# A fused two-layer perceiver block: GpSimd makes the query spreads of all units but the first, the first mixture's weights are all split within the first attention, and the value biases move behind the norm

## The chip, the cores and the metric

The program runs on all 8 cores of one Trainium2 chip, with the same instructions on each and its own eighth of the batch. Nothing passes between cores. The metric is the device time of the slowest core, in microseconds (us).

## The reference

Only the order of the blocks and what each holds matter here. `_layernorm` is a plain one without gain; every matrix is 128 wide except where shown.

```python
x = x + L0_xattn(ln(x), ctx)   # 16 heads of 8; 64 queries, 128 keys of each batch; out @ Wo.T + bo
x = x + L0_attn(ln(x))         # linear attention, residual, norm with g1/b1, gated FFN of 341, norm with g2/b2
x = x + L0_ffn(ln(x))          # router, 16 experts of 64, top 2, and a shared expert of 352
x = x + L1_xattn(ln(x), ctx)   # the same cross attention with a key mask
x = x + L1_attn(ln(x))         # softmax self attention on centred heads
x = x + L1_ffn(ln(x))          # router, 8 experts of 256, top 2, and a shared one
# cross attention:
score = einsum('bhqd,bhkd->bhqk', qh, kh) / sqrt(8)
out   = softmax(score) @ vh
```

## The kernel before

Each core has 8 batches of 64 tokens, 512 tokens in 4 tiles of 128 rows. Each engine runs one written-out instruction queue; semaphores alone tie them together.

**Cross attention** (`CrossAttention`) goes in 8 units, one batch each. A unit's queries have to be spread over the heads: `Spread.make` multiplies a 128x64 piece of Q by a head mask into a 128x512 buffer (line 318). ScalarE copies the spread to bf16 (`copy_queries`, L460), TensorE forms rough scores from the copy (L375, with the mask rows L380), VectorE takes their maxima (L500), TensorE forms the exact scores from the spread itself (L398), adds the maxima (L406), ScalarE takes the exponential (L472), and TensorE weighs the values (L418) and turns the outputs (L426). TensorE's queue of one unit is: turn the maxima of u (L434), scores of u, rough scores of u+1, weigh u-1, turn the outputs of u-2, take the maxima of u. ScalarE's queue of one unit is: copy of u+2, exponential of u, and then what `after_unit(u)` gives it. VectorE's queue ends a unit u that is even with the spread of u+2; GpSimd makes the spreads of 1, 3, 5 and 7. There are 8 buffers for 8 units.

**Weight splits.** The gated FFN and the two mixtures multiply in two fp32r halves, so each weight is split on the chip: ScalarE rounds it (`split_high`, L1449) and GpSimd subtracts (`split_low`, L1454). There are 5 splits for the gated FFN and the gates, then 6 parts of up to 128x768 for the first mixture and 9 for the second. `shared_out` deals the splits over the units of an attention. SyncE's queue loads the parts into a ring of 3 raw buffers, and the load of part k waits until the split of part k-3 is done.

**Other places.** After the first attention come its output projection, norm 1, the linear attention, norm 2, the gated FFN (`ffns[0]`, 3 blocks), norms 3 and 4, the first router and the first mixture. The keys and values of the second attention are projected between the gated FFN and norm 4; VectorE adds the bias to those values (`kv[1].vector_values`, L294) ahead of `norms[4].vector_apply` (L217). `keep_busy` (L133) issues TensorE matmuls whose results nobody reads; 3 of them stand ahead of each of the last two down projections of a `GatedFFN` (L974 to L976), and 17 ahead of norm 4's transposes (L225). In a `GatedFFN`, VectorE's `low` (L1066) subtracts the rounded hidden values that ScalarE's `high` (L1019) makes.

Of the kernel before, what the change touches and what calls it, by code (L numbers as in the profile page):

```python
# [20 lines left out]
ALU = mybir.AluOpType  # L21
# [23 lines left out]
L1_E, L1_F = 8, 256  # L45
PART, RING = 6, 3
DEFERRED = (2, 3)
M0_BLOCKS = L0_E * L0_F // P
# [251 lines left out]
class Spread:  # L300

    def __init__(self, core, source, base, slots, head_mask):

        self.source, self.slots, self.head_mask, self.base = source, slots, head_mask, base
        self.done, self.used = (core.sem("spread_even"), core.sem("spread_odd")), core.sem("spread_used")

# [3 lines left out]
    def make(self, eng, u):  # L312
        to, q = self.slot(u), self.source(u)
        mask = self.head_mask
        for at in range(1, len(q.shape) - 1):
            mask = mask.unsqueeze(at)
        after(eng, self.used, self.base + u + 1 - len(self.slots))
        eng.tensor_tensor(to, q.unsqueeze(len(q.shape) - 1).broadcast_to(to.shape),  # L318
                          mask.unsqueeze(len(q.shape)).broadcast_to(to.shape), ALU.mult).then_inc(self.done[u % 2], 1)

    def wait(self, eng, u):
        eng.wait_ge(self.done[u % 2], self.base // 2 + u // 2 + 1)


class CrossAttention:
# [7 lines left out]
    def __init__(self, core, n, kv, Q, con, den_eps=None, mask=None):  # L333
# [6 lines left out]
        self.buf = core.att  # L340
        self.spread = Spread(core, lambda u: Q[:, u * S:u * S + S], self.u0, core.shared.units, con["head_mask"])
        self.projected, self.q_ready = core.sem("q_projected"), core.sem("q_ready")
# [138 lines left out]

    def gpsimd(self, pool, after_unit):
        for u in range(B):
            if u == 0:
                self.spread_ahead(pool, 1)
                self.spread_ahead(pool, 3)
            if u % 2 == 1 and u + 4 < B:
                self.spread_ahead(pool, u + 4)
            if u > 0:
                after_unit(u - 1)  # L490
        after_unit(B - 1)

    def vector(self, dve, O, between=lambda: None, behind_first=lambda: None):
# [43 lines left out]
        for u in range(B):  # L537
            turned_maxima(u)
            if u == 0:
                behind_first()  # L540
            if u >= 3:
                outputs(u - 3)
            if u + 1 < B:
                maxima(u + 1)
            if u > 0:
                keep_outputs(u - 1)
            if u % 2 == 0 and u + 2 < B:
                self.spread_ahead(dve, u + 2)
        outputs(B - 3)
# [368 lines left out]
class GatedFFN:  # L918
# [3 lines left out]
    def __init__(self, core, n, f0, w0, blocks, X, combT=None, router=None, out_bias=None, out_scale=1.0, apart=0,  # L922
                 apart_to=None):


        self.apart, self.apart_to = apart, apart_to
        self.core, self.n, self.f0, self.blocks, self.X, self.combT = core, n, f0, blocks, X, combT
# [21 lines left out]
    def tensor(self, pe, bank_free, ident):  # L949
# [48 lines left out]
        pe.wait_ge(self.sg_ready, f0 + self.F - 1)  # L998
        for f in (self.F - 2, self.F - 1):
            c.keep_busy(pe, c.bank01[:, self.F % 2, :], 3)  # L1000
            down(f)
# [97 lines left out]
class SelfAttention:  # L1099
# [3 lines left out]
    def __init__(self, core, u0, norm, Y, V, con, O, x):  # L1103
# [3 lines left out]
        self.V = V[:, 0:T]  # L1107
        self.spread = Spread(core, lambda t: self.Y[:, :, S * t:S * t + S], u0, core.shared.tiles, con["head_mask"])
        self.Pr = core.shared.Pr
# [42 lines left out]
    def gpsimd(self, pool):  # L1152

        self.spread.wait(pool, 0)
        self.spread.wait(pool, 1)
        for t in range(2, T):
            pool.wait_ge(self.y_ready, t // 2 + 1)
            self.spread.make(pool, t)
# [146 lines left out]
def perceiver(nc, a, out):  # L1305
    with ExitStack() as stack:
# [101 lines left out]
        def moe_blocks(block_rows, spreads):  # L1408
# [12 lines left out]
        f1, f2 = len(la_blocks), len(la_blocks) + n0  # L1421
        ffns = [GatedFFN(core, 0, 0, 0, la_blocks, halves[0], out_bias=la_bd),
                GatedFFN(core, 1, f1, 0, m0_blocks[M0_BLOCKS:] + m0_blocks[0:M0_BLOCKS], halves[1], combT, routers[0],
# [62 lines left out]
        with nc.Block() as block:  # L1486
# [17 lines left out]
            def _(pool):  # L1504
# [8 lines left out]
                pool.tensor_copy(select_e[:, :], select[:, SELECT_MAX:]).then_inc(selected, 1)  # L1513
                split_after = shared_out(split_low, pool, 0, n_moe0 - DEFERRED[0], 2)
                loaded(pool, "small")

                def after_unit(u):
                    if u == 1:
                        for to, source in ((row_sel[:, :, :], select[:, SELECT_MAX:]),
                                           (max_own[:, :, :], select[:, PAIRS:SELECT_MAX])):  # L1520
                            pool.tensor_copy(to.rearrange("p f (e r) -> p (f e) r", e=2), cols(source, 2, P // 2))\
                                .then_inc(selected, 1)
# [17 lines left out]
                pool.tensor_tensor(x1[:, :, :], x1[:, :, :], cols(b1_all, 1, T), ALU.add).then_inc(x1_affine, 1)  # L1540
                for i in range(n_moe0 - DEFERRED[0], n_moe0):
                    split_low(pool, i)
                norms[3].gpsimd(pool)
# [15 lines left out]
                routers[1].gpsimd(pool, lambda eng: eng.wait_ge(routers[0].c_turned, 1))  # L1559
                att[1].gpsimd(pool, shared_out(split_low, pool, n_moe0, n_moe1 - DEFERRED[1]))  # L1560
                norms[6].gpsimd(pool)
                sa.gpsimd(pool)
                for i in range(n_moe1 - DEFERRED[1], n_moe1):
                    split_low(pool, i)
# [83 lines left out]
            def _(act):  # L1648
# [12 lines left out]
                kv[0].scalar_rounded_from_psum(act, 0)  # L1661
                split_after = shared_out(split_high, act, 0, n_moe0 - DEFERRED[0], 2)

# [7 lines left out]
                load_table(ACT.Silu)  # L1671
                for i in range(n_moe0 - DEFERRED[0], n_moe0):
                    split_high(act, i)

# [16 lines left out]
                for h in range(2):  # L1691
                    att[1].scalar_queries(act, bq[1], h)
                att[1].scalar(act, shared_out(split_high, act, n_moe0, n_moe1 - DEFERRED[1]))
                proj[1].scalar(act)
                sa.scalar_prepare(act)
                sa.scalar(act, lambda t: t < DEFERRED[1] and split_high(act, n_moe1 - DEFERRED[1] + t))
                halves_scalar(act, halves[2], norms[7])
# [4 lines left out]
            def _(dve):  # L1702
# [57 lines left out]
                for t in range(T):  # L1760
# [102 lines left out]
```

## Time and profile before

| what | value |
|---|---|
| median of 3 runs | 254.6 us (254.46 to 254.7) |
| the profiled execution's own time | 254.81 us |
| its span on the slowest core (core 4) | 252.9 us |
| spans of the 8 cores | 240.2 to 252.9 us |
| TensorE busy | 231.3 us, 91% of the span |
| VectorE, ScalarE, GpSimd busy | 164.0, 116.2, 74.7 us |
| share of the chain that ended last | TensorE 72%, VectorE 13%, ScalarE 6%, issue 4% |

The span runs from the first to the last instruction of one core; the time has some 1.9 us more around it. The rows name engines as PE (TensorE matmul), PEld (its weight load), DVE (VectorE), ACT (ScalarE), POOL (GpSimd), SP (SyncE). A busy TensorE here includes the matmuls of `keep_busy`.

### The profile page before, as it was taken

To read this page: it belongs to the slowest core of one execution; us is meant where nothing else is said; L and a number is where in the kernel's file an instruction comes from. 1 tells how busy PE (TensorE), PEld (TensorE's weight loads), DVE (VectorE), ACT (ScalarE), POOL (GpSimd) and SP (SyncE) were. 2 spreads that over 40 slices of the span, in tenths; PEclk is the share of its full clock that TensorE was granted. 3 is DMA by queue.
4 is the path that set the end of the run, shared out by engine and by line. 5 is a ranking of instruction groups with operands and counts; after the bars stand their busy time and mean duration, and the time that the engine had idled before them with its cause. 6 is when DMAs were issued, how large, how long until landed. Compare 5 with 4: busy or idle time off the path is not lost.

```text
span 252.9 us, 4448 instructions; the slowest of 8 cores (240.2 to 252.9 us)
## 1 busy us (share of the span) xinstructions
PE 231.3 (91%) x1638; PEld 148.3 (59%) x1638; DVE 164.0 (65%) x447; ACT 116.2 (46%) x211; POOL 74.7 (30%) x76
## 2 busy tenths in 40 slices
PE   8889999999999989999999999998785989999993
PEld 2566666564555557887445666654234456888861
DVE  2486775656375758767535476548766659888872
ACT  2424665247445155564441564542455155455541
POOL 3670335530572219020081242352552200000000
PEclk9988888888888888888888888889999799999997
DMA  6990002500031000000000024131000000000001
GB/s 142 263 254 16 4 0 71 161 0 3 0 87 39 1 3 0 0 0 3 0 1 0 3 63 127 48 92 49 3 0 4 0 3 0 0 0 3 0 1 41
DMA packets 5301, 9.39 MB, mean 37 GB/s; under 512 B 1184, under 2 KB 2592, under 8 KB 5280
## 3 DMA queue, kind: packets, MB, share of 16 engines
q1 hardware_dynamic: 4992, 9.05, 12.5%
q8 instruction: 13, 0.21, 0.3%
q10 hardware_dynamic: 288, 0.06, 0.1%
q14 instruction: 8, 0.07, 0.1%
HBM read 8.85 MB, written 0.26 MB: 36 GB/s over the span
## 4 chain that ended last, share of the span: by engine, by line
PE 72%; DVE 13%; ACT 6%; issue 4%; POOL 1%; DMA 1%; SPq 0%; DVEq 0%; ACTq 0%; POOLq 0%
PE bank L133 12%; PE bank L956 8%; PE bank L960 8%; PE bank L398 6%; PE bank L418 4%; PE bank L974 3%; PE bank L976 3%; PE bank L975 3%; PE bank L406 3%; PE bank L426 2%; PE bank L380 2%; DVE sa_mx L1258 2%; PE bank L375 2%; PE bank L967 2%; PE bank L256 2%
## 5 line engine op out<-in xcount | busy, mean ns | idle before, releaser
L133 PE MATMUL bank<-busy 128*128 128x512 bf16 x176 | 51.9, 438 | 1.9 <-POOL busy L1505 1.0
L1454 POOL TENSOR_TENSOR moe_l<-raw,moe_h 128x768 fp32r<-128x768 f32 (+1 forms) x15 | 26.8, 1792 | 32.7 <-ACT moe_h L1449 32.7
L133 PEld LDWEIGHTS bank<-busy 128*128 128x128 bf16 x176 | 18.4, 111 | 23.3 <-issue 18.1
L500 DVE TENSOR_REDUCE mneg<-bank 128x8 f32<-128x1024 f32 x16 | 19.6, 1224 | 16.9 <-PE bank L380 12.3
L1025 ACT ACTIVATE work_a<-bank 128x512 f32<-128x512 f32 (+1 forms) x29 | 17.2, 597 | 26.2 <-PE bank L956 26.2
L209 POOL TENSOR_TENSOR rstd<-ve,power 128x2 f32<-128x2 f32 x16 | 11.2, 713 | 47.2 <-DVE ve L187 47.2
L1066 DVE TENSOR_TENSOR work_b<-ffn_h,work_b 128x512 fp32r<-128x512 f32 (+2 forms) x32 | 22.9, 719 | 1.8 <-ACT work_b L1019 1.8
L1077 DVE TENSOR_TENSOR work_a<-work_a,bank 128x512 f32<-128x512 f32 x24 | 16.5, 688 | 10.2 <-PE bank L960 10.1
L1019 ACT ACTIVATE work_b<-ffn_h 128x512 fp32r<-128x512 f32 (+2 forms) x32 | 20.1, 627 | 3.9 <-DVE ffn_h L1091 3.2
L398 PE MATMUL bank<-spread,K 64*128 64x256 f32 x128 | 21.5, 462 | 0.4 <-DVE K L274 0.4
L460 ACT ACTIVATE Q<-spread 128x512 bf16<-128x512 f32 x16 | 10.0, 625 | 23.1 <-DVE spread L318 22.7
L1091 DVE TENSOR_TENSOR ffn_h<-work_a,bank 128x512 f32<-128x512 f32 x24 | 16.3, 680 | 0.0
L974 PE MATMUL bank<-work_b,moe_h 128*128 128x512 f32 (+2 forms) x32 | 14.4, 450 | 1.4 <-DVE work_b L1066 1.3
L398 PEld LDWEIGHTS bank<-spread,K 64*128 64x128 f32 x128 | 12.8, 216 | 3.9 <-issue 0.8
L318 POOL TENSOR_TENSOR spread<-Q,masks 128x512 f32<-128x512 f32 (+1 forms) x10 | 12.6, 1277 | 4.5 <-PE bank L1172 3.3
L956 PE MATMUL bank<-Xh,moe_h 128*128 128x512 f32 (+2 forms) x32 | 13.9, 433 | 0.0
L960 PE MATMUL bank<-Xh,moe_h 128*128 128x512 f32 (+2 forms) x32 | 13.2, 413 | 0.0
L975 PE MATMUL bank<-work_b,moe_l 128*128 128x512 f32 (+2 forms) x32 | 13.2, 412 | 0.0
L960 PE MATMUL bank<-Xl,moe_h 128*128 128x512 f32 (+2 forms) x32 | 13.2, 411 | 0.0
L956 PE MATMUL bank<-Xl,moe_h 128*128 128x512 f32 (+2 forms) x32 | 13.2, 411 | 0.0
L960 PE MATMUL bank<-Xh,moe_l 128*128 128x512 f32 (+2 forms) x32 | 13.1, 411 | 0.0
L976 PE MATMUL bank<-work_b,moe_h 128*128 128x512 f32 (+2 forms) x32 | 13.1, 411 | 0.0
(194 smaller groups left out, 446.8 us busy)
## 6 DMA issues: line engine op xcount, KB each, us to landing
raw<-in_moe_g SPq DMA_DIRECT2D x4, 384.0 KB, 3.4
raw<-in_moe_u SPq DMA_DIRECT2D x4, 384.0 KB, 3.2
raw<-in_moe_d SPq DMA_DIRECT2D x4, 384.0 KB, 3.2
xattn_W<-in_xattn_W SPq DMA_DIRECT2D x2, 320.0 KB, 7.4
rows<-in_rows SPq DMA_DIRECT2D x1, 640.0 KB, 7.8
la_w<-in_la_w SPq DMA_DIRECT2D x1, 533.0 KB, 8.2
ctxT<-in_ctxT SPq DMA_DIRECT2D x2, 256.0 KB, 5.7
raw<-in_moe_g SPq DMA_DIRECT2D x1, 320.0 KB, 11.1
```

What stands on the lines that cost most here:

```text
L133: pe.matmul(bank, self.busy[:, :], cols(self.busy[:, :], 1, 4), start=True, stop=True)
L398: op = pe.matmul(self.score_banks(u)[:, v, at:at + HALF], self.kv.K[head_rows(v), u * SK:u * SK + SK], q[:, at:at + HALF], start=half == 0 ...
L500: dve.tensor_reduce(b["mneg"][:, u % 2, 0:PAIRS].rearrange("p (a g) -> p a g", a=2), c.bank01[:, :, :].rearrange("p a (g k) -> p a g k", k ...
L956: op = pe.matmul(c.bank01[0:r, f % 2, :], w, xs[:, :], start=start, stop=xs is X.Xl)
L960: op = pe.matmul(c.bank23[0:r, f % 2, :], w, xs[:, :], start=start, stop=xs is X.Xl)
L974: pe.matmul(out, k["dh"], b["Hh"][0:r, f % 2, :], start=f in (0, self.apart), stop=False)
L975: pe.matmul(out, k["dl"], b["Hh"][0:r, f % 2, :], start=False, stop=False)
L976: pe.matmul(out, k["dh"], b["Hl"][0:r, f % 2, :], start=False, stop=f in (self.apart - 1, self.F - 1))\
L1019: act.activation(b["Hh"][0:r, f % 2, :], b["h"][0:r, f % 2, :], ACT.Copy).then_inc(self.h_hi, 1)
L1025: act.activation(b["sg"][0:r, f % 2, :], c.bank01[0:r, f % 2, :], ACT.Silu, bias=0.0 if k["bg"] is None else k["bg"]).then_inc(self.sg_rea ...
L1066: dve.tensor_tensor(b["Hl"][0:r, f % 2, :], b["h"][0:r, f % 2, :], f32(b["Hh"][0:r, f % 2, :]), ALU.subtract).then_inc(self.h_lo, 1)
L1454: pool.tensor_tensor(lo, w, f32(hi), ALU.subtract).then_inc(lo_done, 1)
```

## The change

Five edits:

1. Spreads: in both cross attentions VectorE makes only unit 0's. GpSimd makes those of units 1 to 7 in a row, ahead of all its other work of the attention. The semaphores go by the engine that makes a spread, no more by odd and even.
2. Splits: all 6 parts of the first mixture are split within the first attention, from unit 1 on; before, 4 of them were, from unit 2 on, and the last 2 came after the linear attention (ScalarE) and in the gated FFN (GpSimd). GpSimd's copies of the selection rows come after unit 0 and no more after unit 1.
3. The ring of raw buffers has 6 places and no more 3: the load of part k waits for the split of part k-6.
4. The gated FFN has 1 and 0 `keep_busy` matmuls ahead of its last two down projections, and no more 3 and 3. The mixtures keep 3 and 3.
5. The value biases of the second attention stand behind norm 4's apply and `halves_vector`.

```diff
-PART, RING = 6, 3
-DEFERRED = (2, 3)
+PART, RING = 6, 6
+DEFERRED = 3
...
     def gpsimd(self, pool, after_unit):
+        for u in range(1, B):
+            self.spread_ahead(pool, u)
         for u in range(B):
-            if u == 0:
-                self.spread_ahead(pool, 1)
-                self.spread_ahead(pool, 3)
-            if u % 2 == 1 and u + 4 < B:
-                self.spread_ahead(pool, u + 4)
-            if u > 0:
-                after_unit(u - 1)
-        after_unit(B - 1)
+            after_unit(u)
...
                 keep_outputs(u - 1)
-            if u % 2 == 0 and u + 2 < B:
-                self.spread_ahead(dve, u + 2)
...
-        for f in (self.F - 2, self.F - 1):
-            c.keep_busy(pe, c.bank01[:, self.F % 2, :], 3)
+        for f, fillers in zip((self.F - 2, self.F - 1), self.fillers):
+            c.keep_busy(pe, c.bank01[:, self.F % 2, :], fillers)
             down(f)
...
-        self.spread.wait(pool, 0)
         self.spread.wait(pool, 1)
...
-        ffns = [GatedFFN(core, 0, 0, 0, la_blocks, halves[0], out_bias=la_bd),
+        ffns = [GatedFFN(core, 0, 0, 0, la_blocks, halves[0], out_bias=la_bd, fillers=(1, 0)),
...
-                split_after = shared_out(split_low, pool, 0, n_moe0 - DEFERRED[0], 2)
+                split_after = shared_out(split_low, pool, 0, n_moe0, 1)
...
-                    if u == 1:
+                    if u == 0:
...
-                for i in range(n_moe0 - DEFERRED[0], n_moe0):
-                    split_low(pool, i)
                 norms[3].gpsimd(pool)
...
-                split_after = shared_out(split_high, act, 0, n_moe0 - DEFERRED[0], 2)
+                split_after = shared_out(split_high, act, 0, n_moe0, 1)
...
-                for i in range(n_moe0 - DEFERRED[0], n_moe0):
-                    split_high(act, i)
...
+                norms[4].vector_apply(dve)
+                halves_vector(dve, halves[1], norms[4])
                 for k in range(NCK):
                     kv[1].vector_values(dve, k)
-                norms[4].vector_apply(dve)
-                halves_vector(dve, halves[1], norms[4])
                 routers[0].vector(dve)
```

## Rows read from the trace of the kernel before

**Rows 1.** The view of cores: span and mean granted TensorE clock.

```profile
core 4: 252.9 us, clock 0.869
core 7: 241.7 us, clock 0.988
```

**Rows 2.** Stretches of core 4: length, busy time and (instructions) by engine, granted clock, DMA.

```profile
98.00:124.00 26.00, 25.37 (x100) 19.64 (x99) 17.49 (x27) 13.04 (x27) 4.68 (x5) 0.81 0.00 1
...
196.00:210.00 14.00, 13.04 (x57) 7.27 (x55) 8.91 (x46) 5.45 (x11) 1.38 (x2) 0.89 0.01 1
```

**Rows 3.** Timeline, TensorE, first attention: start, length, instruction, [idle before <-releaser].

```profile
24.89 1.34 PE L398 MATMUL bank<-spread,K 64*128 64x256 f32 x8
...
27.04 0.74 PE L418 MATMUL bank<-work_a,V 128*32 128x128 f32 x16 [0.42 <-ACT work_a L472]
...
28.78 1.34 PE L398 MATMUL bank<-spread,K 64*128 64x256 f32 x8
...
32.06 1.34 PE L398 MATMUL bank<-spread,K 64*128 64x256 f32 x8
...
36.07 1.34 PE L398 MATMUL bank<-spread,K 64*128 64x256 f32 x8
```

**Rows 4.** Timeline, ScalarE, first attention, the copy of unit 4.

```profile
25.44 0.63 ACT L460 ACTIVATE Q<-spread 128x512 bf16<-128x512 f32 x1 [2.83 <-DVE spread L318]
```

**Rows 5.** Timeline, VectorE, first attention, the spread of unit 4.

```profile
24.73 0.68 DVE L318 TENSOR_TENSOR spread<-Q,masks 128x512 f32<-128x512 f32 x1
```

**Rows 6.** Timeline, GpSimd, first attention and norm 1.

```profile
10.27 3.48 POOL L318 TENSOR_TENSOR spread<-Q,masks 128x512 f32<-128x512 f32 x3 [1.17 <-ACT Q L358]
...
50.20 0.71 POOL L209 TENSOR_TENSOR rstd<-ve,power 128x2 f32<-128x2 f32 x1 [2.72 <-DVE ve L187]
```

**Rows 7.** The page's DMA issues: times, KB each, us from issue to landing.

```profile
raw<-in_moe_g SPq DMA_DIRECT2D x4, 384.0 KB, 3.4
```

**Rows 8.** Timeline, all engines, end of the gated FFN.

```profile
70.22 3.82 POOL L1454 TENSOR_TENSOR moe_l<-raw,moe_h 128x768 fp32r<-128x768 f32 x2
...
73.51 1.70 DVE L1066 TENSOR_TENSOR work_b<-ffn_h,work_b 128x512 fp32r<-128x512 f32 x2
...
73.60 0.97 PE L133 MATMUL bank<-busy 128*128 128x512 bf16 x3
73.86 0.63 ACT L1019 ACTIVATE work_b<-ffn_h 85x512 fp32r<-85x512 f32 x1 [0.65 <-PE bank L976]
...
75.56 0.97 PE L133 MATMUL bank<-busy 128*128 128x512 bf16 x3
...
76.88 0.43 PE L976 MATMUL bank<-work_b,moe_h 85*128 85x512 f32 x1
```

**Rows 9.** Timeline, all engines, norm 4 and the first router.

```profile
83.58 3.85 PE L133 MATMUL bank<-busy 128*128 128x512 bf16 x14
...
84.61 1.28 DVE L294 TENSOR_TENSOR V<-bank,rows 128x512 f32<-128x512 f32 x2
...
87.25 0.70 PE L225 MATMUL bank<-ident,xn 128*128 128x128 f32 x4
...
91.15 0.23 DVE L851 COPY route_L<-bank 128x68 f32<-128x68 f32 x1 [2.25 <-PE bank L810]
```

**Rows 10.** Timeline, TensorE, second attention.

```profile
145.89 1.34 PE L398 MATMUL bank<-spread,K 64*128 64x256 f32 x8
...
150.50 1.34 PE L398 MATMUL bank<-spread,K 64*128 64x256 f32 x8
...
154.41 1.34 PE L398 MATMUL bank<-spread,K 64*128 64x256 f32 x8
```

**Rows 11.** Timeline, VectorE, second attention, the spread of unit 4.

```profile
145.73 1.27 DVE L318 TENSOR_TENSOR spread<-Q,masks 128x512 f32<-128x512 f32 x1
```

**Rows 12.** Timeline, TensorE, two matmuls that follow each other in the second mixture.

```profile
205.46 0.40 PE L960 MATMUL bank<-Xh,moe_h 128*128 128x512 f32 x1
205.69 0.39 PE L960 MATMUL bank<-Xh,moe_l 128*128 128x512 f32 x1
```

More of the change, by code:

```diff
@@ L300, with __init__ @@
 class Spread:
-    def __init__(self, core, source, base, slots, head_mask):
+    def __init__(self, core, source, base, made, slots, head_mask, by_vector):
         self.source, self.slots, self.head_mask, self.base = source, slots, head_mask, base
-        self.done, self.used = (core.sem("spread_even"), core.sem("spread_odd")), core.sem("spread_used")
+        self.made, self.by_vector = made, by_vector
+        self.vector_done, self.gpsimd_done = core.sem("spread_by_vector"), core.sem("spread_by_gpsimd")
+        self.used = core.sem("spread_used")
     def slot(self, u):
@@ L318, in make @@
         eng.tensor_tensor(to, q.unsqueeze(len(q.shape) - 1).broadcast_to(to.shape),
-                          mask.unsqueeze(len(q.shape)).broadcast_to(to.shape), ALU.mult).then_inc(self.done[u % 2], 1)
+                          mask.unsqueeze(len(q.shape)).broadcast_to(to.shape), ALU.mult)\
+           .then_inc(self.vector_done if u < self.by_vector else self.gpsimd_done, 1)
     def wait(self, eng, u):
-        eng.wait_ge(self.done[u % 2], self.base // 2 + u // 2 + 1)
+        if u < self.by_vector:
+            eng.wait_ge(self.vector_done, self.made[0] + u + 1)
+        else:
+            eng.wait_ge(self.gpsimd_done, self.made[1] + u - self.by_vector + 1)
 class CrossAttention:
@@ L340, in __init__ @@
         self.buf = core.att
-        self.spread = Spread(core, lambda u: Q[:, u * S:u * S + S], self.u0, core.shared.units, con["head_mask"])
+        self.spread = Spread(core, lambda u: Q[:, u * S:u * S + S], self.u0, (n, n * (B - 1)), core.shared.units,
+                             con["head_mask"], 1)
         self.projected, self.q_ready = core.sem("q_projected"), core.sem("q_ready")
@@ L922, in __init__ @@
     def __init__(self, core, n, f0, w0, blocks, X, combT=None, router=None, out_bias=None, out_scale=1.0, apart=0,
-                 apart_to=None):
-        self.apart, self.apart_to = apart, apart_to
+                 apart_to=None, fillers=(3, 3)):
+        self.apart, self.apart_to, self.fillers = apart, apart_to, fillers
         self.core, self.n, self.f0, self.blocks, self.X, self.combT = core, n, f0, blocks, X, combT
@@ L1107, in __init__ @@
         self.V = V[:, 0:T]
-        self.spread = Spread(core, lambda t: self.Y[:, :, S * t:S * t + S], u0, core.shared.tiles, con["head_mask"])
+        self.spread = Spread(core, lambda t: self.Y[:, :, S * t:S * t + S], u0, (2, 2 * (B - 1)), core.shared.tiles,
+                             con["head_mask"], 2)
         self.Pr = core.shared.Pr
@@ L1559, in _ @@
                 routers[1].gpsimd(pool, lambda eng: eng.wait_ge(routers[0].c_turned, 1))
-                att[1].gpsimd(pool, shared_out(split_low, pool, n_moe0, n_moe1 - DEFERRED[1]))
+                att[1].gpsimd(pool, shared_out(split_low, pool, n_moe0, n_moe1 - DEFERRED))
                 norms[6].gpsimd(pool)
                 sa.gpsimd(pool)
-                for i in range(n_moe1 - DEFERRED[1], n_moe1):
+                for i in range(n_moe1 - DEFERRED, n_moe1):
                     split_low(pool, i)
@@ L1692, in _ @@
                     att[1].scalar_queries(act, bq[1], h)
-                att[1].scalar(act, shared_out(split_high, act, n_moe0, n_moe1 - DEFERRED[1]))
+                att[1].scalar(act, shared_out(split_high, act, n_moe0, n_moe1 - DEFERRED))
                 proj[1].scalar(act)
                 sa.scalar_prepare(act)
-                sa.scalar(act, lambda t: t < DEFERRED[1] and split_high(act, n_moe1 - DEFERRED[1] + t))
+                sa.scalar(act, lambda t: t < DEFERRED and split_high(act, n_moe1 - DEFERRED + t))
                 halves_scalar(act, halves[2], norms[7])
```

## The prediction

> **What bounds the kernel now.** I read the view of cores first, since only the slowest core counts. Cores 2 to 5 span 252.1 to 252.9 us at a mean granted clock of 0.87 to 0.88, the other four 240.2 to 241.7 us at 0.99 [rows 1]. The stretches show where: on core 4 the granted clock is 0.81 from about 13 to 173 us (one stretch of it in [rows 2]) and 1.00 behind that, but for some 3 us near 197. So whatever the change gives counts at the slow cores' pace, and something that only frees VectorE or ScalarE counts only where TensorE waits for them. Then the chain of waits: TensorE's own work is 72% of it, and the exceptions are what this change touches. In the first attention the chain leaves TensorE three times for a spread on VectorE, a copy and an exponential on ScalarE; in the second once; and in the gated FFN it goes through a VectorE subtraction and then through `keep_busy` matmuls. For the timing within those places I read the timelines of single engines.
>
> **Edit 1, first attention.** TensorE's exact scores (L398) mark the beat of a unit. An undisturbed unit lasts 32.06 - 28.78 = 3.28 us, but the units in which VectorE makes a spread last 28.78 - 24.89 = 3.89 and 36.07 - 32.06 = 4.01 us [rows 3]. The cause can be followed: VectorE makes the spread of unit 4 behind the maxima, at 24.73 for 0.68 us [rows 5]; ScalarE has then stood idle 2.83 us for it, copies it in 0.63 us [rows 4], and only behind that copy in its queue comes the exponential of unit 2, for which TensorE's weighing waits 0.42 us [rows 3]. Between the weighing and the next scores TensorE has no slack, so the delay goes through. With the spread ready, the copy runs while ScalarE is idle and the exponential starts when the maxima are in. The gain is (3.89 - 3.28) + (4.01 - 3.28) = 1.34 us. The disturbance of unit 0 also costs something, up to 0.13 us by the intervals before these; I leave it at nothing. The next thing to be late would be TensorE itself: its work of a unit fills the 3.28 us.
>
> GpSimd takes 3.48 us for three spreads [rows 6], 1.16 each. Seven in a row from 10.27 end near 18.4. The copy of unit 2 is wanted before the first exponential, at about 17.3 (the first L406 ends there); GpSimd has made spreads 1 and 2 by 12.6, a margin of 4.7 us, and it makes one in 1.16 us where a unit uses one in 3.28. So the spreads cost nothing on the path. Behind the spreads in GpSimd's queue are the selection copies (2.9 us, wanted by the first mixture) and the splits (wanted by the gated FFN); the cover is 20 us and more. If GpSimd were slower than 3.28 us a spread, it would set the beat.
>
> **Edit 1, second attention.** The beat is 154.41 - 150.50 = 3.91 us and one unit lasts 150.50 - 145.89 = 4.61 [rows 10]. The other disturbances are 0.2 us together or hidden by the `keep_busy` matmuls in the first unit. Gain 0.7 us, at most 0.9. This one is long because the spread on VectorE took 1.27 us [rows 11] where it took 0.68 in the first attention; GpSimd was making a spread in the same microsecond. The Trainium skill (SBUF — State Buffer, the list under its diagram) says that VectorE, when it reads two SBUF inputs, and GpSimd take one shared pair of ports for a whole instruction, and the other one blocks; the 1.27 fits. By that rule alone GpSimd's longer run of spreads would be a danger, but VectorE's remaining work in the attentions reads PSUM; the sum stays as it is by the rule and without it.
>
> **Edits 2 and 3.** Per unit ScalarE's splits move one unit earlier, and unit 7 again gets two parts, as before; so its queue ahead of the output projection's copies is as long as it was. Unit 6 gets two parts for one: an exponential (1.0 us) and two splits (1.46 us together, like the pair behind unit 7's exponential now) are 2.5 us in a beat of 3.28, with no copy in that unit. The two splits that go away behind the linear attention stood in an idle time of ScalarE (it waits 1.62 us for TensorE after them), so their removal gives nothing there. GpSimd had 2.72 us idle ahead of norm 1's root [rows 6]; two parts end a little later against the last exponential, no more than a pair of subtractions takes (3.82 us, [rows 8]) less what begins earlier; the pair is dealt by the same rule, so I take the margin as 2 us and the cost as nothing; without that cover it would be up to 1.9 us, one subtraction.
>
> On SyncE's queue the loads of parts 3 to 5 no longer wait and follow part 2 at once; each of 384 KB lands 3.4 us after its issue when alone [rows 7]. They stand behind everything that is needed earlier, so nothing is moved past. DMA is busy until about 20 us now and would be to about 25. Parts 6 to 11 start once the splits of parts 0 to 5 are done, all before the second attention: no split waits for data there now, none will. Cost nothing; at worst, one load's 3.4 us once on ScalarE, against about 1 us idle in a unit.
>
> **Edits 2 and 4 at the end of the gated FFN.** GpSimd's two subtractions run from 70.22 to 74.04, and VectorE's two `low` from 73.51 take 1.70 us [rows 8], the first 1.01 by the chain, the second about 0.68. The second of the three down projections starts when the first `low` ends. With GpSimd silent it ends 0.33 earlier; the single `keep_busy` matmul ahead of it costs nothing. The last down projection now stands behind three fillers from 75.56 [rows 8], 0.262 each by the spacing at norm 4 ((87.25 - 83.58) / 14, [rows 9]), so 0.79 us. Its own inputs are ready earlier: ScalarE's `high` ends at 74.49 [rows 8] and `low` then takes 0.68, to 75.2; the second down projection ends at about 75.2 too. So 0.79 + 0.33 = 1.1 us, with 77.31 (76.88 + 0.43) becoming 76.2. From below: 0.8, if VectorE's subtraction stays long.
>
> **Edit 5.** VectorE's two bias additions take 1.28 us ahead of norm 4's apply [rows 9]. But TensorE is in its 17 fillers until 87.25 and then transposes without a wait [rows 9]; the normed tiles are there 0.3 us before. On the slow cores this gives nothing; the slack only grows. At the new place they run from about 88.9 to 90.2, and VectorE has 2.25 us idle there before 91.15 [rows 9]; TensorE, which now waits for the values ahead of the first mixture, starts that at 91.04. Cost nothing; if that cover of 0.8 us were gone, 0.5 at most.
>
> **Sum.** 1.34 + 0.7 + 1.1 = 3.1 us, against the profiled execution's own 254.81 us (span 252.9 and 1.9 around it), 0.2 above the median of 254.6. From the median: 254.6 - 3.1 = 251.5; the small terms left out (0.13, 0.2) lean to less, so 251.4.
>
> **Rivals.**
> - *Part of it is lost on the way* (12%). Core 4's stretch from 196 to 210 has a granted clock of 0.89 [rows 2], some 3 us at the lower level of 1.2 GHz after the thinly filled self attention; cores 2 and 3 have none there and end together with core 4, which was 0.7 us ahead of them. Moving everything by 3 us can give it to cores 2 and 3: 0.7 us. A lost margin on ScalarE or GpSimd in the first attention costs up to 1.9. Time 252.2 to 253.7.
> - *Nothing to see* (5%). The beats of 3.28 and 3.91 would have to be held up by something else as soon as the spreads are gone; against it stand the undisturbed units. Late spreads from GpSimd are the only way I see for edit 1 not to do what it says. 254.1 to 255.1.
> - *Slower* (8%). The granted 0.81 ends at about 173, where TensorE's load thins out. If the denser program brings it back or keeps it for the second mixture, the spacing of some 170 matmuls there goes from 205.69 - 205.46 = 0.23 us [rows 12] to 0.262, 5.1 us or more, and the time is 254.6 - 3.1 + 5.1 = 256.6. It decides from 60% of that stretch on. The Trainium skill (TensorE: Matmul & The Clock Gate, Part 1, the note on the peak-current limiter) says that a whole die goes to 13/16 of the clock once three cores run dense matmuls, and stays while the load lasts. The 0.81 of four cores agrees; that it left those cores before the dense second mixture shows that its return is not certain.
> - *The low clock stays away* (8%). Then the slowest is a core like core 7 at 241.7 [rows 1]. There the same edits give about 5 us, since TensorE is faster and VectorE's part longer: 241.7 + 1.9 - 5 = 238.6. [...]
>
> **The numbers.** The forecast, 251.4, has 67%; its own range is 250.4 to 252.2. To hold 8 in 10 the range takes in the first rival: 249.8 to 253.8. About 0.2% (0.5 us) is what a measurement of this kernel can tell from no change. Faster: 67 + 12 + 8 = 87%; same 5%; slower 8%.
>
> **What would show it.** In the changed profile of a slow core: L398 every 3.28 us through the first attention from unit 2 on and every 3.91 in the second; no wait of L460 for a spread of VectorE; seven spreads in a row on GpSimd, with its last subtraction still ending before norm 1's root; no GpSimd subtraction in the gated FFN, all `low` at 0.68, its last down projection about 1.1 us sooner after its first; norm 4's transposes still directly behind the fillers. I am wrong if the beats stay uneven, if ScalarE becomes the one TensorE waits for in units 4 to 7, or if the granted clock of the slow cores is another one over a long stretch.

## The result and the profile after

The changed kernel takes 251.38 us (median of 4 runs, 251.16 to 251.44) against 254.56 us (4 runs, 254.46 to 254.7): ratio 0.9863, 95% interval 0.9845 to 0.9882. Forecast were 251.4 us and a gain of 3.1; it is 3.2. The profiled execution took 251.16 us. Executions in which one half of the chip was slower than the other are left out of every ratio that has an interval here. These are two cores of the profiled execution in the view of cores.

```profile
core 2: 249.3 us, clock 0.868
...
core 4: 236.0 us, clock 1.000
```

Again four cores (2, 3, 6 and 7) have a mean granted clock near 0.87 and set the time [rows 1]. Lines have moved: L398 is now L406, the old L406 (adds the maxima) is L414, L418 is L426, L460 is L468, L472 is L480, L318 is L321, L1019 is L1020, L1066 is L1067, L974 to L976 are L975 to L977, and the splits L1449 and L1454 are L1450 and L1455.

TensorE's timeline in the first attention of core 2, the exact scores of units 2 to 6, which answer to [rows 3]:

```profile
20.95 1.34 PE L406 MATMUL bank<-spread,K 64*128 64x256 f32 x8
...
24.22 1.34 PE L406 MATMUL bank<-spread,K 64*128 64x256 f32 x8
...
27.50 1.34 PE L406 MATMUL bank<-spread,K 64*128 64x256 f32 x8
...
30.78 1.34 PE L406 MATMUL bank<-spread,K 64*128 64x256 f32 x8
...
34.06 1.34 PE L406 MATMUL bank<-spread,K 64*128 64x256 f32 x8
```

Every unit shown is 3.27 or 3.28 us long; the 3.89 and 4.01 are gone. (Units 0 and 1 last 3.20 and 3.22 us, before 3.21 and 3.41.) ScalarE's timeline of the same core and GpSimd's show why and that nothing has come in their place:

```profile
30.75 1.03 ACT L480 ACTIVATE work_a<-bank 128x1024 f32<-128x1024 f32 x1 [1.54 <-PE bank L414]
...
32.53 0.62 ACT L468 ACTIVATE Q<-spread 128x512 bf16<-128x512 f32 x1
...
40.33 1.02 ACT L480 ACTIVATE work_a<-bank 128x1024 f32<-128x1024 f32 x1 [0.64 <-PE bank L414]
```

```profile
9.78 7.48 POOL L321 TENSOR_TENSOR spread<-Q,masks 128x512 f32<-128x512 f32 x7
...
39.14 6.59 POOL L1455 TENSOR_TENSOR moe_l<-raw,moe_h 128x768 fp32r<-128x768 f32 x4 [1.84 <-ACT moe_h L1450]
48.18 0.71 POOL L209 TENSOR_TENSOR rstd<-ve,power 128x2 f32<-128x2 f32 x1 [2.45 <-DVE ve L187]
```

ScalarE no longer waits for a spread ([rows 4] had 2.83 us); each exponential waits for TensorE's L414 alone, and ahead of the last one, behind two splits, 0.64 us of slack are left. GpSimd's seven spreads take 1.07 us each and its last subtraction ends 2.45 us before norm 1's root (2.72 in [rows 6]).

The second attention, TensorE (answers to [rows 10]):

```profile
142.92 1.34 PE L406 MATMUL bank<-spread,K 64*128 64x256 f32 x8
...
146.82 1.34 PE L406 MATMUL bank<-spread,K 64*128 64x256 f32 x8
...
150.73 1.34 PE L406 MATMUL bank<-spread,K 64*128 64x256 f32 x8
```

3.90 and 3.91 us, where 4.61 stood. And the end of the gated FFN, all engines (answers to [rows 8]):

```profile
70.68 0.55 PE L975 MATMUL bank<-work_b,moe_h 128*128 128x512 f32 x1
...
71.59 0.45 PE L133 MATMUL bank<-busy 128*128 128x512 bf16 x1
71.86 0.63 ACT L1020 ACTIVATE work_b<-ffn_h 85x512 fp32r<-85x512 f32 x1 [0.66 <-PE bank L977]
72.24 0.55 PE L975 MATMUL bank<-work_b,moe_h 128*128 128x512 f32 x1 [0.20 <-DVE work_b L1067]
72.52 0.69 DVE L1067 TENSOR_TENSOR work_b<-ffn_h,work_b 85x512 fp32r<-85x512 f32 x1 [0.33 <-ACT work_b L1020]
...
73.26 0.55 PE L975 MATMUL bank<-work_b,moe_h 85*128 85x512 f32 x1
...
73.90 0.43 PE L977 MATMUL bank<-work_b,moe_h 85*128 85x512 f32 x1
```

The first down projection of the kernel before, ahead of what [rows 8] shows:

```profile
72.69 0.55 PE L974 MATMUL bank<-work_b,moe_h 128*128 128x512 f32 x1
```

From the first down projection to the end of the last: 74.33 - 70.68 = 3.65 us (74.33 is 73.90 + 0.43), before 77.31 - 72.69 = 4.62.

**The ledger** of the low-clock cores, by TensorE's timeline (core 4 before, core 2 after; the last stage between cores 3 and 5 before and cores 3, 6 and 7 after, which have no stretch at half clock there):

| stage | before | after | gain | forecast |
|---|---|---|---|---|
| first attention, scores of unit 0 to scores of unit 7 | 24.36 | 22.81 | 1.55 | 1.34 |
| to the gated FFN's first down projection | 33.34 | 33.34 | 0 | 0 |
| down projections of the gated FFN | 4.62 | 3.65 | 0.97 | 1.1 |
| to norm 4's transposes | 9.94 | 9.95 | 0 | 0 |
| norm 4's transposes to the second attention's scores | 47.02 | 47.01 | 0 | 0 |
| second attention, unit 0 to unit 7 | 28.15 | 27.26 | 0.89 | 0.7 |
| from there to the last matmul | 86.2 | 86.4 | -0.2 | 0 |

The sum is 3.2 us, the measured difference. The last line is a loss that the forecast did not have; the experiments show where it lies.

### The profile page after: what moved, and what is told of

Read it like the earlier page. It is cut to its first block, busy times and chain, and to the rows that moved or that the text cites. A ratio compares the mean times of both kernels' runs of the same rounds, so it can differ in the third digit from the quotient of the medians.

```text
span 249.3 us, 4437 instructions; the slowest of 8 cores (235.1 to 249.3 us)
## 1 busy us (share of the span) xinstructions
PE 229.6 (92%) x1633; PEld 148.3 (59%) x1633; DVE 159.8 (64%) x441; ACT 116.3 (47%) x211; POOL 80.2 (32%) x82
## 4 chain that ended last, share of the span: by engine, by line
PE 76%; DVE 12%; ACT 4%; issue 3%; POOL 1%; DMA 1%; SPq 0%; DVEq 0%; POOLq 0%; ACTq 0%
PE bank L133 12%; PE bank L957 8%; PE bank L961 8%; PE bank L406 8%; PE bank L426 4%; PE bank L975 4%; PE bank L414 3%; PE bank L977 3%; PE bank L976 3%; PE bank L434 3%; PE bank L388 2%; DVE sa_mx L1259 2%; PE bank L383 2%; PE bank L968 2%; PE bank L256 2%
## 5 line engine op out<-in xcount | busy, mean ns | idle before, releaser
L133 PE MATMUL bank<-busy 128*128 128x512 bf16 x171 | 50.5, 438 | 1.9 <-POOL busy L1506 1.0
L1455 POOL TENSOR_TENSOR moe_l<-raw,moe_h 128x768 fp32r<-128x768 f32 (+1 forms) x15 | 26.3, 1762 | 27.7 <-ACT moe_h L1450 27.7
L1067 DVE TENSOR_TENSOR work_b<-ffn_h,work_b 128x512 fp32r<-128x512 f32 (+2 forms) x32 | 22.6, 706 | 2.1 <-ACT work_b L1020 2.1
L1078 DVE TENSOR_TENSOR work_a<-work_a,bank 128x512 f32<-128x512 f32 x24 | 16.5, 688 | 10.3 <-PE bank L961 10.1
L1020 ACT ACTIVATE work_b<-ffn_h 128x512 fp32r<-128x512 f32 (+2 forms) x32 | 20.0, 626 | 3.9 <-DVE ffn_h L1092 3.2
L406 PE MATMUL bank<-spread,K 64*128 64x256 f32 x128 | 21.5, 462 | 0.4 <-DVE K L274 0.4
L321 POOL TENSOR_TENSOR spread<-Q,masks 128x512 f32<-128x512 f32 (+1 forms) x16 | 18.5, 1191 | 3.6 <-DVE spread L321 3.6
L480 ACT ACTIVATE work_a<-bank,mask_bias 128x1024 f32<-128x1024 f32 x8 | 8.9, 1115 | 17.1 <-PE bank L414 17.1
L1092 DVE TENSOR_TENSOR ffn_h<-work_a,bank 128x512 f32<-128x512 f32 x24 | 16.3, 680 | 0.0
L975 PE MATMUL bank<-work_b,moe_h 128*128 128x512 f32 (+2 forms) x32 | 14.3, 447 | 1.5 <-DVE work_b L1067 1.5
L406 PEld LDWEIGHTS bank<-spread,K 64*128 64x128 f32 x128 | 12.8, 216 | 3.9 <-issue 0.8
L480 ACT ACTIVATE work_a<-bank 128x1024 f32<-128x1024 f32 x8 | 8.2, 1024 | 12.8 <-PE bank L414 12.8
L976 PE MATMUL bank<-work_b,moe_l 128*128 128x512 f32 (+2 forms) x32 | 13.2, 412 | 0.0
```

The lines of the kernel that those rows point to most:

```text
L133: pe.matmul(bank, self.busy[:, :], cols(self.busy[:, :], 1, 4), start=True, stop=True)
L406: op = pe.matmul(self.score_banks(u)[:, v, at:at + HALF], self.kv.K[head_rows(v), u * SK:u * SK + SK], q[:, at:at + HALF], start=half == 0 ...
L480: act.activation(b["Pr"][:, u % 2].rearrange("p (v n) -> p v n", v=2), self.score_banks(u)[:, :, :], ACT.Exp, scale=SCALE, bias=bias).then ...
L975: pe.matmul(out, k["dh"], b["Hh"][0:r, f % 2, :], start=f in (0, self.apart), stop=False)
L976: pe.matmul(out, k["dl"], b["Hh"][0:r, f % 2, :], start=False, stop=False)
L1020: act.activation(b["Hh"][0:r, f % 2, :], b["h"][0:r, f % 2, :], ACT.Copy).then_inc(self.h_hi, 1)
```

## Experiments

e1 to e4, e5 to e8 and e9 to e11 are three groups, each timed on one chip beside the kernel before. Beside the median time the table has the median span of all cores whose mean granted clock was under 0.9, over all executions of the kernel; it moves less. The ratio is time to time before; there is none for e1 to e4 and e7. Rows of e2, e3, e4 and e10 have the line numbers of the kernel before, the others those of the changed one.

| run | time, us | before, same group | span of the low-clock cores | before | ratio, 95% interval |
|---|---|---|---|---|---|
| e1, edit 1 alone | 252.12 | 254.99 | 249.9 | 252.7 | - |
| e2, fillers alone | 254.83 | 254.99 | 252.25 | 252.7 | - |
| e3, splits and ring alone | 254.86 | 254.99 | 252.1 | 252.7 | - |
| e4, GpSimd's odd spreads first | 254.03 | 254.99 | 252.0 | 252.7 | - |
| e5, changed, 14 fillers at norm 4 | 250.76 | 255.34 | 248.1 | 252.6 | 0.9816 (0.9788 to 0.9843) |
| e6, as e5, biases back | 250.67 | 255.34 | 248.2 | 252.6 | 0.9807 (0.9772 to 0.9842) |
| e7, changed, ring of 3 | 254.37 | 255.34 | 251.7 | 252.6 | - |
| e8, as e5, mixtures' fillers 1 and 0 | 251.25 | 255.34 | 248.25 | 252.6 | 0.9836 (0.9799 to 0.9873) |
| e9, the changed kernel again | 251.63 | 255.15 | 249.15 | 252.5 | 0.9876 (0.9833 to 0.9919) |
| e10, changed without edit 1 | 254.17 | 255.15 | 251.6 | 252.5 | 0.9976 (0.9958 to 0.9994) |
| e11, as e5, fillers in the self attention | 250.23 | 255.15 | 248.0 | 252.5 | 0.9849 (0.9805 to 0.9894) |

### Edit 1 alone, and everything but edit 1

```diff
 def gpsimd(self, pool, after_unit):        # e1: this and the semaphores, on the kernel before
+    for u in range(1, B):
+        self.spread_ahead(pool, u)
...
-            if u % 2 == 0 and u + 2 < B:    # VectorE
-                self.spread_ahead(dve, u + 2)
```

> The kernel before with edit 1 alone: GpSimd makes the spreads of units 1 to 7 in a row, everything else as before (for the self attention only the names of the semaphores). Theory (the spread on VectorE delays ScalarE's copy and the exponential queued behind it, and TensorE feels it in every second unit): the beats of the first attention are all 3.2 to 3.3 us and those of the second all 3.9 on the cores with a granted clock of 0.81; 1.5 + 0.9 us less, 2.4 us faster, nothing else in the trace moves. Rival (the gain of the changed kernel in the attentions comes with the splits that begin earlier, or with the ring): beats stay uneven or the gain is under 1.5 us.

The beats are 3.28 and 3.91 us as in the changed kernel, and so are the lengths of the attentions (core 3: 22.82 and 27.27 us). That is 2.4 us by the stages, 2.8 by spans, 2.9 by medians. The rival falls: neither the splits nor the ring are needed for it.

The changed kernel was run once more in a group with the kernel that lacks edit 1 alone.

> The changed kernel once more, on the chip and in the hour of the two others of this group, as their yardstick: 3.1 to 3.6 us faster than the kernel before by the stages (1.5 in the first attention, 1.0 at the end of the gated FFN, 0.9 in the second attention, less 0.2 given back), beats of 3.28 and 3.91 us.

251.63 us against 255.15, with beats of 3.28 and 3.91 us as in the first profile of it. The gain repeats.

> The changed kernel with edit 1 undone: VectorE makes the spreads of 2, 4 and 6 again and GpSimd those of 1, 3, 5 and 7 as before; splits, ring, fillers and biases as changed. Theory (edit 1 makes the even beats, and the earlier splits make the spreads on VectorE dearer, since GpSimd's subtractions now lie beside them): unit beats of 3.9 to 4.1 in the first attention and 4.61 and 4.11 in the second; 2.4 to 2.8 us slower than the changed kernel, 0.7 to 1.0 faster than the kernel before. Rival (the edits add up without touching each other): 2.4 slower exactly, beats of 3.89 and 4.01 as before.

2.5 us slower than the changed kernel by medians and by spans. On core 3 the units 3 and 5 are 4.01 and 4.02 us long where 3.89 and 4.01 stood before: one has grown by 0.12. So the edits do touch each other: VectorE's spread then lies beside a GpSimd subtraction that the change has moved there. On that core, VectorE and then GpSimd:

```profile
24.79 0.80 DVE L318 TENSOR_TENSOR spread<-Q,masks 128x512 f32<-128x512 f32 x1
```

```profile
23.41 1.64 POOL L1454 TENSOR_TENSOR moe_l<-la_w,moe_h 128x682 fp32r<-128x682 f32 x1 [6.78 <-ACT moe_h L1449]
25.00 1.49 POOL L318 TENSOR_TENSOR spread<-Q,masks 128x512 f32<-128x512 f32 x1
```

Both spreads are longer than alone (0.68 and about 1.04); VectorE's 0.12 us are the 0.12 us of the unit. On core 2 of e3, whose clock is still 1.00 there, VectorE's takes 1.06 us. That is the clash of [rows 11] again, and e4 tests it by itself.

### GpSimd's odd spreads first

```diff
             if u == 0:
-                self.spread_ahead(pool, 1)
-                self.spread_ahead(pool, 3)
-            if u % 2 == 1 and u + 4 < B:
-                self.spread_ahead(pool, u + 4)
+                for odd in range(1, B, 2):
+                    self.spread_ahead(pool, odd)
```

> The kernel before, only that GpSimd makes its four spreads (units 1, 3, 5, 7) in a row at the start of each attention; VectorE still makes those of 2, 4 and 6 in the loop. So no spread of GpSimd lies beside one of VectorE in the second attention. Theory (the long unit of 4.61 us in the second attention has two causes: the place of the spread in VectorE's queue, and the clash of two spreads that makes VectorE's one last 1.27 us instead of 0.68): the unit falls to about 4.1 us, the same as the other disturbed one, and 0.4 to 0.6 us are gained; the first attention keeps its 3.9 and 4.0. Rival (no clash; 1.27 us has another cause): the 4.61 stays, no change.

VectorE's spread of unit 4 in the second attention, core 5, then TensorE's scores around it:

```profile
145.53 0.68 DVE L318 TENSOR_TENSOR spread<-Q,masks 128x512 f32<-128x512 f32 x1
```

```profile
145.69 1.34 PE L398 MATMUL bank<-spread,K 64*128 64x256 f32 x8
149.72 1.34 PE L398 MATMUL bank<-spread,K 64*128 64x256 f32 x8
```

1.27 has become 0.68 and 4.61 has become 4.03: 0.58 of the 0.89 us of the second attention came from two spreads made at once, the rest from their place in VectorE's queue. The first attention kept 3.89 and 4.02. So the two spreads do clash, as the rule of the Trainium skill named in the prediction (SBUF — State Buffer) has it. That the one that starts first keeps its length fits one row of the kernel before: GpSimd's spread beside [rows 11] began at 145.41, 0.32 us ahead of VectorE's, and took its 1.04 us.

### The gated FFN's end: fillers alone, splits alone

```diff
-            c.keep_busy(pe, c.bank01[:, self.F % 2, :], 3)    # e2: 1 and 0 for the gated FFN
+            c.keep_busy(pe, c.bank01[:, self.F % 2, :], fillers)
...
-                for i in range(n_moe0 - DEFERRED[0], n_moe0):  # e3, with ring 6 and all 6 splits from unit 1
-                    split_low(pool, i)
```

> The kernel before with the fillers of the gated FFN alone: 1 and 0 ahead of its last two down projections instead of 3 and 3; GpSimd's two subtractions still lie beside. Theory (the last down projection stands behind three fillers of 0.26 us each, the second one waits for VectorE in any case): from the first down projection's start to the last one's end 3.9 to 4.1 us instead of 4.62, so 0.5 to 0.7 us faster, the rest of the 0.97 us coming from VectorE's subtraction when GpSimd is silent. Rival (the fillers alone make all of it): 3.65 us, 1.0 us faster. Second rival (without fillers the granted clock falls behind the FFN): slower.

> The kernel before with edits 2 and 3 alone: all six parts of the first mixture are split within the first attention, ring of 6; spreads, fillers and biases as before. Theory (the splits are hidden where they go; where they are taken away only VectorE's first subtraction of 1.01 us shrinks to 0.68): 0.2 to 0.3 us faster at the most, since the last down projection stands behind its three fillers, and all other stages as before. Rival (two splits more in the first attention cost ScalarE's queue something there): beats of units 4 to 7 longer than before by 0.3 us or more, 0.5 us slower or more.

By the stage: e2 has 3.83 us from the first down projection's start to the last one's end, so the fillers alone give 0.79, more than I expected and just what three of them take (0.262 each); e3 has 4.26, so silent GpSimd alone gives 0.36. Together they would be 1.15, and the changed kernel has 0.97. On core 1 of e2, VectorE's pair beside GpSimd still takes 1.70 us, and the last down projection follows at once on the one before:

```profile
73.56 1.70 DVE L1066 TENSOR_TENSOR work_b<-ffn_h,work_b 128x512 fp32r<-128x512 f32 x2
...
75.61 0.43 PE L974 MATMUL bank<-work_b,moe_h 85*128 85x512 f32 x1
```

In the changed kernel the second one is early enough for the last to wait for VectorE (73.26, above): the two edits compete for the same wait. As whole kernels both are within 0.2% of the kernel before by time (0.45 and 0.6 us less by spans). e3 pays 0.12 us of its 0.36 for the dearer spread above (its first attention takes 24.48 us where 24.36 stood), and that is all of its rival that came.

The second rival of e2 came on two of its eight cores. Core 1 kept 0.81 there, but cores 3 and 4 went to half the clock behind the FFN. Core 4, the slowest of that profile, in two stretches:

```profile
70.00:73.00 3.00, 1.99 (x7) 1.22 (x6) 1.33 (x2) 0.89 (x2) 0.19 (x1) 0.81 0.68 225
73.00:77.00 4.00, 3.79 (x8) 2.02 (x9) 2.87 (x15) 2.70 (x5) 0.89 (x2) 0.55 0.03 11
```

It took 11.15 us from its last down projection to norm 4's transposes, where 9.95 is usual, and so lost more than the fillers gave. Core 3 of e10, the slowest there, did the same (11.26 us). Of the profiles with 1 and 0 fillers at this place 3 of 72 cores have the stretch, none of them in the two profiles of the changed kernel; of those with 3 and 3 none of 32. Whether the fewer fillers bring it is open.

### Norm 4: fewer fillers, and the biases back

```diff
-                core.keep_busy(pe, core.bank67[:, 0, :], 17)
+                core.keep_busy(pe, core.bank67[:, 0, :], 14)
```

> The changed kernel with 14 instead of 17 fillers ahead of norm 4's transposes. Theory (with the value biases moved, norm 4's tiles are ready some 0.6 us before TensorE's fillers end on a core with a granted clock of 0.81, so the fillers alone hold the path there): from the last down projection of the gated FFN to norm 4's transposes 9.3 to 9.4 us instead of 9.95, 0.6 us faster than the changed kernel, 3.8 us faster than the kernel before. Rival (VectorE holds it as well, the fillers fill only a wait): 9.9 us, no gain over the changed kernel.

From the last down projection to the transposes 9.17 us on core 5, against 9.95: all three fillers (0.78 us). By spans e5 takes 1.05 us less than e9. The fillers held the path.

> The run before this one with edit 5 undone: value biases ahead of norm 4's apply again, 14 fillers. Theory (edit 5 is worth nothing while 17 fillers hold the path, and about 0.3 us once they don't; 0.35 us of slack were there before the change): from the last down projection to norm 4's transposes 9.6 us, 0.3 us more than with the biases moved. Rival (edit 5 is worth its 1.28 us of VectorE as soon as the fillers are out of the way): 10.2 us or more. Second rival (edit 5 does nothing at all): the same as with the biases moved.

9.16 us to the transposes and 0.09 more from there to the second attention. My 0.3 was wrong, and VectorE's rows of e6's core 5 beside TensorE's show why:

```profile
81.58 1.28 DVE L294 TENSOR_TENSOR V<-bank,rows 128x512 f32<-128x512 f32 x2
82.78 1.11 DVE L217 TENSOR_SCALAR xn<-x,meanvar,rstd 128x128 f32<-128x128 f32 x4
83.45 0.85 PE L225 MATMUL bank<-ident,xn 128*128 128x128 f32 x4
```

The transposes need one tile each and begin while VectorE still makes the last two. A slack counted to the end of the fourth tile is too small. Edit 5 is worth 0.1 us with 14 fillers. With 17 the ledger shows it worth nothing (9.94 and 9.95 us).

### The ring

```diff
-PART, RING = 6, 6
+PART, RING = 6, 3
```

> The changed kernel with a ring of 3 raw buffers instead of 6. The load of part 3 then waits for the split of part 0, and so on, while the parts are wanted one or two units earlier than before. Theory (the ring of 6 is what lets six parts be split within one attention: with 3 ScalarE waits for loads of 3 to 4 us in units 6 and 7, and the exponentials are queued behind that wait): units 6 and 7 and the output projection of the first attention later by 1 to 4 us in all, the second attention as in the changed kernel. Rival (the loads land in time in any case, the ring is only comfort): no change against the changed kernel.

ScalarE, core 0, behind the last exponential of the first attention:

```profile
40.43 1.02 ACT L480 ACTIVATE work_a<-bank 128x1024 f32<-128x1024 f32 x1 [0.64 <-PE bank L414]
41.97 0.84 ACT L1450 ACTIVATE moe_h<-raw 128x768 fp32r<-128x768 f32 x1 [0.51 <-DMA raw<-in_moe_d]
44.13 0.74 ACT L1450 ACTIVATE moe_h<-raw 128x640 fp32r<-128x640 f32 x1 [1.31 <-DMA raw<-in_moe_d]
44.77 0.43 ACT L611 ACTIVATE OT<-bank 128x128 f32<-128x128 f32 x2
```

ScalarE waits 1.8 us for loads, with the output projection's copies queued behind, and behind that comes a stretch of 3 to 4 us at half the clock (47 to 51 us): from the last scores to the linear attention 16.5 us against 13.7. By spans e7 is 2.5 us slower than e9, each measured in its own group. So without the ring of 6 edit 2 would have eaten most of the gain; alone the ring was not run. The waits came only in unit 7, none ahead of an exponential, where I had expected some.

### Fillers elsewhere

```diff
-                 apart_to=None, fillers=(3, 3)):    # e8
+                 apart_to=None, fillers=(1, 0)):
...
+        c.keep_busy(pe, c.bank45[:, 0, :], 4)       # e11, ahead of the first turn of the maxima
...
             weigh(t)                                # e11, self attention
+            c.keep_busy(pe, c.bank45[:, 0, :], 4 if more else 3)
```

> The changed kernel with 14 fillers ahead of norm 4 and with 1 and 0 fillers ahead of the last two down projections of both mixtures too (3 and 3 in the changed kernel). Theory (the last down projection of a mixture stands behind three fillers of 0.26 or 0.23 us as in the gated FFN, while VectorE and ScalarE need about 1.4 us behind the last hidden values): 0.2 to 0.5 us less at the end of each mixture, 0.4 to 1.0 us faster than the run with 14 fillers alone. Rival (there the fillers fill a real wait for VectorE): no change. Second rival (the granted clock falls to the lower level behind the first mixture, since TensorE is thinner there): slower by up to 2 us.

No gain: norm 4 to norm 5 takes 40.35 us with and without. At the end of the first mixture TensorE waits for VectorE, 0.91 us in this row of core 3:

```profile
118.70 0.55 PE L975 MATMUL bank<-work_b,moe_h 128*128 128x512 f32 x1 [0.91 <-DVE work_b L1067]
```

In a mixture VectorE has another multiplication ahead of each subtraction (L1092), and the same three fillers that cost 0.79 us in the gated FFN cost nothing there. On two cores they were worth something: cores 4 and 5 went to half the clock behind the first mixture, as the second rival had it, and core 4 took 41.15 us from norm 4 to norm 5. Its stretches:

```profile
112.00:115.00 3.00, 1.52 (x5) 0.55 (x3) 0.69 (x1) 1.05 (x3) 0.00 (x0) 0.81 0.00 0
115.00:118.00 3.00, 2.94 (x9) 1.61 (x10) 2.04 (x10) 1.67 (x3) 0.04 (x1) 0.51 0.02 5
```

No other profile has it at this place.

> The changed kernel with 14 fillers ahead of norm 4, and with 4 fillers ahead of the self attention's first turn of the maxima, 4 behind each of its first two weighings and 3 behind the last two, where TensorE waits 0.8 to 1.1 us for VectorE or ScalarE. Theory (the stretch of some 3 us at a granted clock of 0.5 that some cores have near 192 to 199 follows on the thin self attention, costs such a core 0.9 us and decides which core is the last; with TensorE filled it stays away): no core with that stretch before 240 us, 0.5 to 0.9 us faster than the run with 14 fillers alone. Rival (the fillers of 0.22 us each overlap the path there): self attention longer by 0.3 to 1 us, no gain or a loss. Second rival (the stretch comes from elsewhere): it is still there on some cores, no gain.

250.23 us against 251.63 of the changed kernel on the same chip, the lowest median of all (its ratio, 0.9849, is no better than e5's 0.9816), and the self attention is no longer than before (37.3 us from the last scores to norm 7's transposes). No core of its profile has the half-clock stretch, but in the profiles of the changed kernel (twice) and of e5 it is on one core of eight each, and the span differs from e5's by 0.1 us. So what the fillers in the self attention add is open; the gain that is shown is that of norm 4.

### What is given back

The two stretches of core 3 before, and those of core 3 after, and those of core 0 of e10 (length; busy by engine; granted clock, DMA share and GB/s at the end):

```profile
15.00:173.00 158.00, 150.38 (x1075) 96.35 (x1075) 99.44 (x286) 74.65 (x132) 54.38 (x48) 0.81 0.13 39
175.00:190.00 15.00, 12.50 (x195) 5.68 (x193) 10.52 (x20) 8.00 (x20) 7.50 (x5) 1.00 0.00 1
```

```profile
14.00:171.00 157.00, 150.51 (x1085) 97.08 (x1086) 97.25 (x289) 74.11 (x131) 61.85 (x56) 0.81 0.14 40
173.00:190.00 17.00, 12.31 (x214) 5.93 (x214) 11.56 (x26) 9.51 (x19) 9.21 (x5) 1.00 0.01 2
```

```profile
40.00:69.00 29.00, 26.20 (x157) 15.06 (x155) 17.34 (x68) 14.61 (x33) 12.92 (x11) 1.00 0.23 68
71.00:229.00 158.00, 147.86 (x1036) 95.88 (x1035) 103.81 (x286) 71.83 (x131) 42.04 (x35) 0.81 0.03 9
231.00:240.00 9.00, 9.00 (x40) 7.30 (x39) 7.64 (x13) 4.78 (x9) 0.00 (x0) 1.00 0.00 1
```

The low clock lasted 159 to 162 us on all 76 cores that have it in the thirteen profiles, whether it began at 13 or at 70 us. It does not end with a stage. Before, it ended some 11 us behind the second attention's last scores; after the change 13 us behind them, so some 2 us of the self attention that had been at 1.00 lay under it. The `keep_busy` matmuls and the centring there took 0.2 us more, the last line of the ledger.

This loss is a step and no share of the gain: e3, only 0.24 us ahead at that point, has 86.4 us behind the last scores as well, and e5, 4.2 us ahead, has no more. Of the kernel before there is one profile only, and in e9's group the gain was 3.35 us by spans and 3.5 by medians, nearer to the 3.4 of the three stages than to 3.2. So that the change itself gives 0.2 us back is not shown.

## Why the prediction was right, step by step

- **Edit 1.** The mechanism is shown by e1 (both attentions' gain, alone) and e10 (uneven beats again without it). Terms: first attention 1.34 forecast, 1.55 measured. The missing 0.2 is the term that I left at nothing: the spread in unit 0 also delayed unit 1 (3.41 to 3.22 us). Second attention 0.7 forecast, 0.89 measured; the left-out 0.2 was real (4.11 to 3.91). My attribution of the long unit to two spreads at once is shown by e4, 0.58 us of it. No run moved VectorE's spread to an earlier place in its own queue; so the runs do not tell whether GpSimd was needed or an earlier place would have done.
- **Edits 2 and 3.** Cost nothing where they go, as forecast. The margin on ScalarE ahead of the last exponential is 0.64 us, on GpSimd 2.45 (I said 2). That the ring matters came out only in e7: I had priced a wait for loads and not said that the ring is what avoids it. "Cost nothing where they go" leans on edit 1: without it they make a spread on VectorE dearer (0.12 us in e3 and e10).
- **End of the gated FFN.** 1.1 forecast, 0.97 measured. The term mis-sized is the last down projection: it starts 2.58 us after the first (I had 2.5), and it takes 1.07 us. My sum had 0.96, the time from the end of the fillers by their spacing (76.35) to 77.31. My lower end, 0.8, is what e2 gives with VectorE's subtraction still long.
- **Edit 5.** Nothing, as forecast, since 17 fillers hold the path; e5 shows that they do. The 0.3 us of slack on VectorE was mis-sized, see e6.
- **Luck in the sum.** The attentions gave 0.4 us more than their terms, the FFN 0.13 less, and the last stage lost 0.2 for which I had no term. They cancel, so 251.4 is nearer than its steps deserve.
- **Rival "slower".** It did not come; in both profiles of the changed kernel the low clock ended at 172 to 175 us, ahead of the second mixture. Its condition looks wrong: what puts the low clock over the second mixture is a late beginning. On core 0 of e10 it began near 70 us, and that core took 4.0 us longer behind the last scores than core 2 (90.5 against 86.5 us) and as much less up to the gated FFN. The Trainium skill (TensorE: Matmul & The Clock Gate, Part 1) has it stay while the load lasts; in e10 it left core 0 at 229 to 231 us while TensorE was busy throughout (9.00 of 9 us right behind). The measurement decides. The prediction also took the 0.81 of four cores for agreement with it. The level agrees; a whole die does not, since cores 2 to 5 are two of one die and two of the other.
- **Rival "part of it is lost on the way".** In the changed kernel the stretch at half the clock is on core 2, which took 87.2 us behind the last scores where its neighbours took 86.4, but core 7 without it ended together with core 2 (249.2 and 249.3 us), so nothing was lost by it.
- **Rival "the low clock stays away".** It was priced at 5 us for the other cores: their median span went from 240.7 us (before, in e9's group) to 235.8 (e9), 4.9 us. One execution of the kernel before with all cores near 1.00 took 243.17 us and one of e1 240.18.

## What to carry to other kernels

Look at the beat of a loop unit by unit before adding up busy times: two interleaved lengths can point to a helper operation in the wrong queue, and the shorter length tells what there is to gain. What sits behind the helper's consumer in the same queue (here the exponential behind the copy) is what the path feels. Fillers that keep TensorE busy need the same reading each: three of them cost 0.79 us at one place, 0.78 at another and nothing at a third, and only the wait beside them tells. Read every core behind such a place and not one: where fillers had been taken away, single cores lost 0.8 to 1.3 us to half the clock.

## What the runs showed of the hardware

- The low granted clock (0.81) came to changing sets of cores, always in pairs (0 and 1, 2 and 3, 4 and 5, 6 and 7), from two to all eight in 119 of 122 executions and to none in three. In the profiles it began at 12 to 15 or 67 to 71 us and lasted 159 to 162 us.
- A spread on VectorE (0.68 us alone) took 0.80, 1.06 and 1.27 us beside GpSimd work that reads SBUF, and GpSimd's own took up to 1.49 against about 1.04.
- A stretch of 3 to 4 us at a granted clock of 0.5 followed on idle time of TensorE: near 184 to 199 us on single cores after the self attention (core 4 of the kernel before was busy 1.41 of the 2.8 us ahead of it), on core 1 of e4 in the first attention (19 to 22 us; busy 1.86 of the 3 us ahead of it), in e7 on all eight cores behind the wait for loads (on core 1 busy 0.56 of 2 us), and at the places named above in e2, e10 and e8. The same idle time does not always bring it: core 2 of the kernel before was busy 1.47 of the 2.8 us at the same place of the program and stayed at 1.00.
